# Leaving the dummy TensorE products out of the recurrence of an LSTM fused with attention

## What was changed

The dummy products at the end of chosen steps are removed, with the waits on semaphores that belong to them, as are the two written into `misc` at steps 3 and 4 where B is over CHUNK. The `warm` products of the last part's first turn stay.

```diff
-                def fillers(st):
-
-                    if ph == 0:
-                        return 0
-                    if B > CHUNK:
-                        return int(st in (9, 10, 11, 14))
-                    return int(st in (0, 3, 5, 8, 9, 12, 14))
-
-                def keep_warm():
-
-                    bank = S[{5: 3, 8: 1, 9: 1}.get(st, 0) if B <= CHUNK else int(st == 11)]
-                    if st == 14 and B > CHUNK:
-                        pe.wait_ge(exp_done[0], QUADS * T + 1)
-                    if B > CHUNK:
-                        pass
-                    elif st == 12:
-                        pe.wait_ge(exp_done[0], QUADS * T + 1)
-                    elif st == 5:
-                        wait_scores_read(pe, ph, n, QUADS - 1)
-                    elif st == 3:
-                        wait_scores_read(pe, ph, n, 0)
-                    mm(bank[:, P:2 * P], ident[:, :], tri[:, :], start=True, stop=True, skip_group_check=True)
...
                     if st == 3 and new:
                         open_misc("img1")
-                        if B > CHUNK:
-                            mm(misc[:, P:2 * P], ident[:, :], tri[:, :], start=True, stop=True, skip_group_check=True)
...
                     if st == image_at and old:
                         open_misc("pv")
-                        if B > CHUNK:
-                            mm(misc[:, P:2 * P], ident[:, :], tri[:, :], start=True, stop=True, skip_group_check=True)
...
-                    for _ in range(fillers(st)):
-                        keep_warm()
```

## The computation

```python
def step(carry, xp_t):
    prev_h, prev_c = carry
    h_bar = xp_t + prev_h @ Wh
    i = jax.nn.sigmoid(h_bar[:, 0:Hdim])
    f = jax.nn.sigmoid(h_bar[:, Hdim:2 * Hdim])
    o = jax.nn.sigmoid(h_bar[:, 2 * Hdim:3 * Hdim])
    g = jnp.tanh(h_bar[:, 3 * Hdim:4 * Hdim])
    next_c = f * prev_c + i * g
    next_h = o * jnp.tanh(next_c)
    return ((next_h, next_c), next_h)
...
scores = jnp.einsum('bhqd,bhkd->bhqk', q, k) / jnp.sqrt(jnp.float32(HDIM))
scores = jnp.where(causal[None, None], scores, jnp.float32(MASK_OUT)) + mask
out = jnp.einsum('bhqk,bhkd->bhqd', jax.nn.softmax(scores, axis=-1), v)
...
x = x + _L0_cond_ref(x, cond_1024, L0_cond_Wx, L0_cond_Wh, L0_cond_b)
x = x + _L1_cond_ref(x, cond_1024, mask_Bx1x1xS_ff0, L1_cond_c_attn_w, ...)
```

## Baseline

| what | value |
|---|---|
| median of 3 runs | 2258.95 us (2257.46 to 2260.73) |
| profiled execution: time, span | 2259.72 us, 2257.9 us |
| TensorE (PE) busy | 2038.3 us, 90% of the span |
| VectorE (DVE) busy | 1648.2 us, 73% |
| ScalarE (ACT) busy | 1020.4 us, 45% |
| chain that ended last | PE 64%, DVE 27%, ACT 6%, issue 3% |
| L473 dummies (two records each) | 640 matmul records, 143.3 us busy |
| mean granted TensorE clock (1 is full speed) | 0.998 |

### Its profile

One profiled execution on the slowest core, in us unless ns is written; L12 is line 12 of the kernel. 1 busy time (PEld: TensorE's weight loads), 2 busy tenths in 40 slices (PEclk: granted clock), 3 DMA queues, 4 the chain that ended last, 5 costly groups with the idle time before them and its releaser, 6 DMA issues.

```text
span 2257.9 us, 139350 instructions
## 1 busy us (share of the span) xinstructions
PE 2038.3 (90%) x59756; PEld 1599.3 (71%) x59756; DVE 1648.2 (73%) x14473; ACT 1020.4 (45%) x4956; POOL 2.0 (0%) x5
## 2 busy tenths in 40 slices
PE   7888888888888889988999999999999999999998
PEld 5556666666776777777777777777777777777776
DVE  6777767767777777777777777777777777877854
ACT  2333344444444444444444444454455445455544
POOL 0000000000000000000000000000000000000000
PEclk9999999999999999999999999999999999999999
DMA  4010000000000000000000000000000000000000
GB/s 150 32 50 32 32 23 13 4 4 13 8 13 4 13 9 4 13 4 13 9 13 4 4 13 9 13 4 14 4 9 13 4 13 9 4 4 4 4 6 7
DMA packets 10520, 34.01 MB, mean 15 GB/s; under 512 B 1573, under 2 KB 4773, under 8 KB 9769
## 3 DMA queue, kind: packets, MB, share of 16 engines
q1 hardware_dynamic: 9480, 24.95, 3.1%
q10 hardware_dynamic: 418, 0.14, 0.0%
HBM read 15.64 MB, written 9.44 MB: 11 GB/s over the span
## 4 chain that ended last, share of the span: by engine, by line
PE 64%; DVE 27%; ACT 6%; issue 3%; DMA 0%; ACTq 0%
PE gates_ps L316 34%; DVE gates_t L956 12%; ACT tanh_oc L792 6%; DVE state L958 5%; DVE h_ring L964 5%; PE gates_o_ps L325 4%; DVE products L946 4%; PE scores_ps L372 4%; PE misc_ps L533 3%; PE scores_ps L386 3%; PE misc_ps L414 2%; PE misc_ps L534 2%; PE misc_ps L592 2%; PE scores_ps L375 1%; PE misc_ps L593 1%
## 5 line engine op out<-in xcount | busy, mean ns | idle before, releaser
L316 PE MATMUL gates_ps<-Wh,h_ring 128*2 128x96 f32 (+1 forms) x32768 | 876.0, 247 | 204.9 <-DVE h_ring L964 194.8
L316 PEld LDWEIGHTS gates_ps<-Wh,h_ring 128*2 128x2 f32 (+1 forms) x32768 | 644.6, 97 | 399.7 <-DVE h_ring L964 365.3
L784 ACT ACTIVATE state<-gates_t 128x6 f32<-128x6 f32 x2048 | 386.9, 213 | 971.7 <-DVE gates_t L956 971.6
L956 DVE STREAM_TRANSPOSE gates_t<-gates_ps 128x96 f32<-128x96 f32 x2048 | 459.1, 262 | 420.1 <-PE gates_ps L316 414.1
L792 ACT ACTIVATE tanh_oc<-state 128x4 f32<-128x4 f32 x2048 | 381.7, 206 | 162.0 <-DVE state L946 162.0
L946 DVE CUSTOM_DVE_ANT_1 products<-state 128x4 f32<-128x4 f32 x4096 | 423.4, 159 | 0.0
L325 PE MATMUL gates_o_ps<-Wh,h_ring 128*2 128x64 f32 (+3 forms) x16384 | 417.0, 219 | 1.2 <-issue 1.2
L964 DVE SCALAR_TENSOR_TENSOR h_ring<-tanh_oc 128x2 f32<-128x2 f32 x2048 | 329.0, 161 | 113.9
L946 DVE DVE_READ_ACCUMULATOR2_ANT state<- 128x1 f32 x4096 | 337.6, 82 | 0.0
L325 PEld LDWEIGHTS gates_o_ps<-Wh,h_ring 128*2 128x2 f32 (+3 forms) x16384 | 319.7, 98 | 1.4 <-issue 1.4
L958 DVE STREAM_TRANSPOSE state<-gates_o_ps 128x64 f32<-128x64 f32 x1024 | 255.5, 250 | 1.5 <-PE gates_o_ps L325 1.4
(11 more groups left out here) (149 smaller groups left out, 1417.0 us busy)
## 6 DMA issues: line engine op xcount, KB each, us to landing
gate_inputs<-PT SPq DMA_DIRECT2D x14, 512.0 KB, 2.8
xp_st<-gate_inputs SPq DMA_DIRECT2D x14, 512.0 KB, 3.9
out<-out_rows SPq DMA_DIRECT2D x16, 128.0 KB, 2.0
xT<-x_t SPq DMA_DIRECT2D x1, 1664.0 KB
kv_all<-wx SPq DMA_DIRECT2D x2, 512.0 KB, 5.3
Wh<-wh SPq DMA_DIRECT2D x2, 512.0 KB, 8.5
Wqk<-w_qk SPq DMA_DIRECT2D x1, 1024.0 KB
kv_all<-b_x SPq DMA_DIRECT2D x1, 512.0 KB, 10.3
```

What stands on the lines that cost most here:

```text
L316: last = mm(gp[b][LANES * j:LANES * j + BATCH * (st + 1), 0:IFG], lhsT, rhs[:, at:at + IFG], start=start, stop=stop, skip_group_check=True ...
L784: nc.scalar.activation(gates[:, b, :, 0:O_AT].rearrange("p r g -> p g r"), Tsb[b][:, :].rearrange("p (g r) -> p g r", g=O_AT)[:, :, BATCH ...
L956: v.transpose(Tsb[b][:, :], gp[b][:, 0:IFG]).then_inc(ifg_done[b], 1)
```

## Timing with the edit

Change in run time: +0.71%.

The changed kernel takes 2275.6 us (median of 6 runs, 2263.86 to 2281.78), the kernel before 2258.78 us beside it (2257.46 to 2260.73). The ratio is 1.0071, 95% interval 1.0049 to 1.0092: slower by 0.7%. The executions of the kernel before lie within 3.3 us, those of the changed one within 18 us. The profiled execution was the fastest of the six, 2263.86 us with a mean granted clock of 0.989; the others had 0.978 to 0.984.

The account below looks back on a forecast made before the run. The recurrence was taken as the bound: 1,024 serial steps of 2.07 us, 2,120 of 2,259 us. Clock falls losing 42 to 45 us, with a few gained back (misc dummies, about 6 us), gave 2300 us, range 2250 to 2390 us.

Parts of the forecast that it names:

- A dummy in a gap costs nothing: Recurrence, slack step: the L473 dummy ends at 705.05 us, gate products wait until 705.39 us; removal gives nothing directly.
- The dummies in `misc` are on the path: Turns with five or more key blocks: L555 takes 0.42 us of a 2.34 us step; removal gains about 6 us.
- The clock falls among neighbouring lean steps: Recurrence steps left with little but narrow gate products: lower clock adds 0.65 us per step, about 1 us per fall.
- A fall in most turns, about 40 of 56: Turns of the recurrence: about 40 of 56 have a fall of some 1.6 steps, 42 to 45 us lost.
- Being busy with small products does not guarantee the full clock: Last part: the clock fell to 0.52 with TensorE recorded busy throughout, so small products don't guarantee full clock.
- The way to the other side: Recurrence: clock stays full, only the 6 us of misc dummies remain, 2252 us; chance of over 0.2% faster 0.22.

Follow-up runs that it names:

- the second: The changed kernel run again with no edit, for a second profile and more executions: 2271.55 us median of 10, ratio of the nine shortest 1.0055.

## Afterwards

### Why the prediction was right in its direction and too large in its size

The main cause of the measured outcome: without the dummy products TensorE's granted clock falls to half (0.50) at times in the recurrence, behind lean steps that have little but gate products, and everything in series with the gate products waits for it. In the first profile of the changed kernel eleven falls cost 15.6 us, against 8 us that the removal of the products gave back. With the products put back at a width of 4 columns the clock stayed at 0.997 or more and the kernel took 2255.5 us; with their waits put back and no products the clock was 0.985 or less and it took 2294.1 us. So it is the products that hold the clock, and their waits alone do not; products without the waits were not run.

Point by point:

- *A dummy in a gap costs nothing.* This held for most: in the step in which the forecast saw a gap, the next gate products started 2.07 us later with the dummy and without it, and only the idle time grew, from 0.34 to 0.77 us. It was missed that one of these places is no gap: in turns 1 and 5 of each phase after the first step 14 is full, and its dummy cost 0.22 us in 14 turns, 3.1 us in all.
- *The dummies in `misc` are on the path, at most 0.27 us in 24 turns, about 6 us.* Right in mechanism for the one at step 4: it was 0.21 us, 4.9 us in all. The forecast took the step's 2.34 us from the chain; the timeline has 2.27 us. The one at step 3 cost nothing, as that step took about 2.05 us in both kernels. With the 3.1 us the gain is 8 us.
- *The clock falls among neighbouring lean steps, and each fall costs about 1 us.* Mostly so: two lean steps stand before the fall that was followed step by step, and a turn with a fall of 3.41 us in phase 4 is 1.04 to 1.08 us longer; in phase 7 it is about 1.35 us. The gate products of 1.51 us from which the price was taken did run at half clock, which was granted from 12.27 to 15.68 us in the kernel before. But with only the dummies of steps 3 and 4 taken out, a fall came where just one of the two steps before it was lean.
- *A fall in most turns, about 40 of 56.* This is the step that failed: the term for the number of falls was too large. In the first profile falls stand in 11 turns, in the second in 3. An estimate for the median execution: the six executions had a mean clock of 0.982, so 2 x 0.018 x 2270 us = 82 us at half clock, less about 9 us that the kernel before has at 0.998, 73 us, or 21 falls of 3.41 us; at 0.35 us each this is 26 us, where the forecast had 42 to 45 us. Less the gain of 8 us, that is about 18 us; 17 us were measured, and 41 us had been forecast (the forecast's own terms, 42 to 45 us less about 6 us, give 36 to 39 us). The falls do not come at every lean place. Why one turn falls and the next one, with the same work, doesn't isn't settled by these runs.
- *Being busy with small products does not guarantee the full clock.* As an observation this held. The fall in the last part, from which it was read, was absent in the first profile of the changed kernel; in the second one a fall of 3.41 us stands at the same kind of product, behind 4.59 us of which TensorE was busy for 4.49 us. But it says nothing of how often the lean steps fall, and dummies of 4 columns held the clock in the recurrence as those of 128 did. As a ground for 40 falls it was too weak, although the direction came out.
- *The way to the other side, the clock at full everywhere and the gain of about 6 us alone left, 2252 us.* It is real, but for single executions of a partial change: with the dummies of steps 3 and 4 alone kept, one execution had no fall in the recurrence and took 2253.1 us, while the median was 2261.6 us. The gate products of a step, put at 1.2 us there, take 1.09 us from the start of the first to the end of the last in the timeline.

### What to carry to other kernels

A product that does nothing but fill a gap can pay for itself through the clock: judge it by the granted clock of many executions, since a single profile here showed a quarter of the forecast falls and the fastest time of six. Look for the places where such a product stands on the path, because there it costs in every turn (0.21 and 0.22 us here). In this kernel the filler needed no full width: one of 4 columns held the clock as well and took 0.1 us less.

### What was not expected of the hardware

- A fall can last far longer than the lean steps before it: 3.41 us in most cases, but 10.24 us and 34.13 us in phase 1 of the changed kernel, where there is little attention work.
- Falls also came while TensorE was recorded busy: in the last part of the kernel before and of the changed one for 3.41 us, and with the waits alone put back for 30.72 us, all 30.72 us of them busy.
- Falls come in series at the same step: in the first profile of the changed kernel at step 4 of five neighbouring turns in phase 4, and of every second turn in phase 7.
- The changed kernel had a mean clock between 0.967 and 0.991 in 16 executions, and 2260.7 to 2298.4 us with it; with all dummies in place the kernel before stayed within 0.997 to 0.999.
